# Where three sets of transfers and a run of idle matmuls stand in an edge-attention-expert kernel

## The chip, the cores and the metric

The kernel runs on all 8 cores of one Trainium2 chip. Each core runs the same program and holds all 32 images, its own four first. The metric is the device time of the slowest core in microseconds (us); the number shown for a kernel is the median over its runs.

## The reference

32 colour images of 256 x 256 are turned to gray, filtered with two 3 x 3 Scharr kernels, and the absolute edges are averaged. Each edge image is then a sequence of 256 tokens with 256 channels. It goes through quantised attention (16 heads of 16 channels), a residual with layer norm, a mixture of 16 experts plus two shared ones, and another layer norm.

```python
gray = jnp.einsum('bchw,c->bhw', x, w)[:, None]
edges = jax.lax.conv_general_dilated(gray, scharr, (1, 1), 'SAME', ...)
h = jnp.sqrt(jnp.square(edges)).sum(axis=1) / 2

xq = fake_quant(x, axis=-1)           # scale per channel, over all images and tokens
wq = fake_quant(qkv_w, axis=0)
qkv = xq @ wq.T + qkv_b               # then heads
attn = softmax(einsum(fake_quant(q), fake_quant(k)) * scale)
out = einsum(attn, fake_quant(v))     # q, k, v: one scale each, over the whole tensor
...
return fake_quant(out) @ fake_quant(proj_w, axis=0).T + proj_b
```

A scale over a whole tensor means that no image can be quantised before the last one is known. So each core computes edges, queries, keys and values of all 32 images, and only the last stages work on its own four.

## The kernel before

There are four blocks, one after another, and in each of them five engines run programs of their own that wait on each other by semaphores.

**Convolution** (lines 208 to 480). A turn `i` handles two images, `a` = 0 and 1; there are 16 turns (`HALF`). An image is loaded by SP into `xin[a]`, scaled by ScalarE (`red`, L301), summed to gray by two instructions of VectorE (`grays`, L389 and L392), split into a high part by ScalarE (`high`, L316) and a low part by GpSimd (`low`, L277). TensorE multiplies it with banded matrices (`conv`, L454): 36 matmuls an image, in two halves `k`. ScalarE takes the absolute value (`absx`, L309) and VectorE adds both directions and keeps the maximum (`edges`, L400). Each buffer exists once per `a`. ScalarE's order in a turn is, for each `a`: `red(i + 1, a)`, `high(i + 1, a)`, `absx(i, a)`. So the evacuation of an image stands behind the next image in the same buffer, and TensorE needs both before it can begin that next image.

The banded matrices are made from the nine taps of either filter at the start: ScalarE makes the first row of taps (L327), VectorE adds the others (L358), and both stand ahead of the first gray on their engines.

SP has one list: the taps, images 0 and 1, the five transfers of weights and biases (L224 to L228), then an image each time its buffer's gray is done (`load`, L214), and after turns 0 and 1 a store of the core's own edges (`spill`, L220). VectorE works on the weights beside its turns, through the table `beside`: `maxima` in turn 1, `minima` in turn 2, `weight_scales` in turn 3. GpSimd rounds them from turn 5 on (`weight`). GpSimd also clears and fills buffers of attention at the start: `Tm`, `ext`, two key buffers and three value buffers (L266 to L272).

**Projection to queries, keys and values** (lines 484 to 700). 16 chunks (`NCH`) of two images. TensorE multiplies (L537, L548), ScalarE evacuates queries and keys (L596), VectorE evacuates values and finds extremes (L630 to L648), and SP stores each chunk to `qkv_scratch` (L693 and L695). The value buffers `vt` are two, so VectorE's evacuation of chunk n waits for the store of chunk n - 2. After chunk 2, SP loads the first two images of attention back into the two buffers `raw` (L149).

**Attention** reads `raw` image by image, and then the **projection and experts** follow. Neither is touched, but the memory that the change fills or loads at another place is used there.

`keep_clock` (L65 to L69) issues matmuls whose result nobody reads. It is used between the blocks.

Of the kernel before, what the change touches and what calls it, by code (L numbers as in the profile page):

```python
# [13 lines left out]
P = 128  # L14
B = 32
N = 256
C = 256
KC = C // P
T = B * N
H, D = 16, 16  # L20
G, J = 4, 4
# [43 lines left out]
def keep_clock(nc, count, bank, identb, ints):  # L65


    for _ in range(count):
        nc.tensor.matmul(bank, identb[:, :], ints, start=True, stop=True)  # L69
# [25 lines left out]
def build(nc, x, scharr, qkv_w, qkv_b, qkv_b_col, proj_w, proj_b_col, router_t, e_bias, gate_t, up_t, down_t, out):  # L95
# [10 lines left out]
    with ExitStack() as whole:  # L106
# [11 lines left out]
        pb = keep("proj_bias", [P, KC])  # L118
# [19 lines left out]
        k_place = [keep(f"K{r}", [P, J * G * N], BF16) for r in range(3)]  # L138
# [3 lines left out]
        V = [keep(f"V{r}", [P, 2, H, 32]) for r in range(3)]  # L142
        Tm = keep("neg_max_parts", [P, 2, G, P], BF16)
# [3 lines left out]
        def load(sp, n):  # L147

            sp.dma_start(raw[n % 2][:, :, :], qkv_s[n]).then_inc(s_ld[n % 2], 16)  # L149
# [8 lines left out]
        with ExitStack() as ab:  # L158
# [5 lines left out]
            qb = sb("qkv_bias", [P, 6])  # L164
            vb = sb("v_bias", [P, C])
# [5 lines left out]
            with ExitStack() as st:  # L171
# [4 lines left out]
                w_raw = sb("w_raw", [P, 8, C])  # L176
# [20 lines left out]
                pc = [st.enter_context(nc.psum_tensor(f"pc{a}", [P, 2, N], F32)) for a in range(4)]  # L197
# [8 lines left out]
                HALF = B // 2  # L206

                with nc.Block() as block:
                    @block.sync
                    def _(sp):  # L210
                        def load(b, i, a):

                            sp.wait_ge(s_gray[a], i)
                            sp.dma_start(xin[a][:, :, :, :], x[b]).then_inc(s_x[a], 16)  # L214

                        def spill(i):

                            for k in range(4):
                                sp.wait_ge(s_h[k], i + 1)
                            sp.dma_start(hs[:, :, i * CH:i * CH + CH], hT[:, :, i * CH:i * CH + CH]).then_inc(s_spill, 16)  # L220
                        sp.dma_start(taps[:, :], scharr.rearrange("f o a b -> o (f a b)").broadcast_to([P, 18])).then_inc(s_tap, 16)
                        load(0, 0, 0)
                        load(1, 0, 1)
                        sp.dma_start(w_raw[:, 0:6, :], qkv_w.rearrange("(t p) c -> p t c", p=P)).then_inc(s_w, 16)  # L224
                        sp.dma_start(w_raw[:, 6:8, :], proj_w.rearrange("(t p) c -> p t c", p=P)).then_inc(s_w, 16)
                        sp.dma_start(qb[:, :], qkv_b_col).then_inc(s_w, 16)
                        sp.dma_start(pb[:, :], proj_b_col).then_inc(s_w, 16)
                        sp.dma_start(vb[:, :], qkv_b.rearrange("(o n) -> o n", o=1)[:, 2 * C:3 * C].broadcast_to([P, C])).then_inc(s_w, 16)  # L228

                        def turn(i):  # L230
                            load(i * 2 + 4, i + 2, 0)
                            load(i * 2 + 5, i + 2, 1)
                            if i < OCH:
                                spill(i)
                        load(2, 1, 0)
                        load(3, 1, 1)
                        for i in range(HALF - 2):
                            turn(i)
                        sp.wait_ge(s_spill, 16 * OCH)
                        sp.wait_ge(s_w, 80)  # L240

                    @block.gpsimd
                    def _(pool):
                        nc.gpsimd.memset(diag[:], 0.0).then_inc(s_zero, 1)
                        nc.gpsimd.memset(ident[:], 0.0).then_inc(s_zero, 1)
                        pool.wait_ge(s_zero, 2)

                        pool.wait_ge(s_border, 2)


                        for dy in range(3):
                            nc.gpsimd.affine_select(out=diag[:, dy, :], in_=diag[:, dy, :], compare_op=ALU.not_equal,
                                                    fill=1.0, base=3 - dy, pattern=[[-1, BW]],
                                                    channel_multiplier=1).then_inc(s_diag, 1)
                        nc.gpsimd.affine_select(out=ident[:, :], in_=ident[:, :], compare_op=ALU.not_equal,
                                                fill=1.0, base=0, pattern=[[-1, P]],
                                                channel_multiplier=1).then_inc(s_diag, 1)

                        nc.gpsimd.memset(own[:, :, :], 1.0).then_inc(s_mask, 1)
                        pool.wait_ge(s_mask, 1)  # L260
                        nc.gpsimd.affine_select(out=own[:, :, :], in_=own[:, :, :], compare_op=ALU.is_ge, fill=0.0, base=0,
                                                pattern=[[-D, 2], [-32, J]], channel_multiplier=1).then_inc(s_mask, 1)
                        pool.wait_ge(s_mask, 2)
                        nc.gpsimd.affine_select(out=own[:, :, :], in_=own[:, :, :], compare_op=ALU.is_ge, fill=0.0, base=D - 1,
                                                pattern=[[D, 2], [32, J]], channel_multiplier=-1).then_inc(s_mask, 1)
                        nc.gpsimd.memset(Tm[:, :, :, :], 0.0)  # L266
                        nc.gpsimd.memset(ext[:, :, :], 0.0)
                        for r in range(2):
                            nc.gpsimd.memset(k_place[r][:, G * N:3 * G * N], 0.0)
                        for r in range(3):  # L270
                            nc.gpsimd.memset(V[r][:, :, :, D:D + 1], 1.0)
                            nc.gpsimd.memset(V[r][:, :, :, D + 1:32], 0.0)  # L272

                        def low(i, a):

                            pool.wait_ge(s_gh[a], i + 1)
                            nc.gpsimd.tensor_tensor(gl[a][:, :, :], gray[a][:, :, :], gh[a][:, :, :].bitcast(F32), ALU.subtract).then_inc(s_gl[a], 1)  # L277

                        def weight(t):

                            pool.wait_ge(s_wq, 1)
                            nc.gpsimd.tensor_scalar(w_y[:, t, :], w_raw[:, t, :], winv[:, t:t + 1], MAGIC, ALU.mult, ALU.add).then_inc(s_wi, 1)
                            pool.wait_ge(s_wi, 2 * t + 1)
                            nc.gpsimd.tensor_scalar(w_y[:, t, :], w_y[:, t, :], 1.0, -MAGIC, ALU.mult, ALU.add).then_inc(s_wi, 1)
                            if t < 6:
                                pool.wait_ge(s_wi, 2 * t + 2)
                                nc.gpsimd.tensor_scalar(wdq[:, t, :], w_y[:, t, :], wsc[:, t:t + 1], 0.0, ALU.mult, ALU.add).then_inc(s_wd, 1)
                        for i in range(HALF):
                            for a in range(2):
                                low(i, a)  # L290
                                if 5 <= i < 9:
                                    weight((i - 5) * 2 + a)

                    @block.scalar
                    def _(act):
# [46 lines left out]
                    def _(dve):  # L342
# [80 lines left out]
                                nc.vector.tensor_copy(wT[:, q, :], pW[q][:, :])  # L423


                        beside = {0: masks, 1: maxima, 2: minima, 3: weight_scales, HALF - 6: proj_ints, HALF - 3: transposed}
                        for i in range(HALF):
                            if i + 1 < HALF:
                                grays(i + 1, 0)
# [9 lines left out]
                    def _(pe):  # L439
                        def conv(i, a):  # L440

                            pe.wait_ge(s_gh[a], i + 1)
                            for k in range(KC):
# [15 lines left out]
                                                skip_group_check=True)  # L459
                                last.then_inc(s_conv[m], 1)  # L460

                        pe.wait_ge(s_bh, 1)
                        for i in range(HALF):
                            for a in range(2):
# [16 lines left out]
            with ExitStack() as st:  # L481
# [28 lines left out]
                with nc.Block() as block:  # L510
# [177 lines left out]
                    @block.sync  # L688
                    def _(sp):
                        for n in range(NCH):  # L690
                            a = n % 2
                            sp.wait_ge(s_qk, 4 * n + 4)
                            sp.dma_start(qkv_s[2 * n:2 * n + 2, :, 0:4, :].rearrange("i p m t -> p i m t"), qk[n % QB][:, :, :, :]).then_inc(s_qst[n % QB], 16)  # L693
                            sp.wait_ge(s_vt, 2 * n + 2)
                            sp.dma_start(qkv_s[2 * n:2 * n + 2, :, 4:6, :].rearrange("i p t c -> p i t c"),  # L695
                                         vt[a][:, :, :].rearrange("p (i t) c -> p i t c", i=2)).then_inc(s_vst[a], 16)
                            if n == 2:

                                sp.wait_ge(s_qst[0], 16)
                                sp.wait_ge(s_vst[0], 16)  # L700
                                load(sp, 0)
                                load(sp, 1)


# [1164 lines left out]
```

## Time and profile before

| What | us |
|---|---|
| median of 3 runs | 881.96 |
| lowest and highest of them | 880.27, 935.49 |
| the profiled execution's own time | 881.39 |
| its span on the slowest core | 879.7 |
| TensorE busy in the span | 826.1 (94%) |
| VectorE busy | 682.3 (78%) |
| ScalarE busy | 523.1 (59%) |
| GpSimd busy | 428.9 (49%) |

A matmul counts as busy also while the clock of TensorE is lowered, and matmuls are pipelined, so a busy TensorE is not TensorE at its best. In the views PE is TensorE, DVE is VectorE, ACT is ScalarE, POOL is GpSimd, and SPq is SP's queue of DMA issues. A row of a timeline reads: start, duration, engine, line, operation, output, input, shapes, count, and in brackets how long the engine had been idle before it and who ended that.

### The profile page before, as it was taken

The page shows a single profiled execution, that of the slowest core. Times are in us where ns is not written, and L with a number is a line of the kernel's source. Part 1 is how long each engine was busy: PE and PEld are TensorE (multiplying, and loading weights), DVE is VectorE, ACT ScalarE, POOL GpSimd, SP SyncE. Part 2 cuts the span into 40 slices and gives each one's busy share as a digit, 9 for nine tenths or more (in the row PEclk, how much of TensorE's full clock was granted, in tenths as well). Part 3 has the DMA queues.
Part 4 walks back from the last instruction along what each step waited for, and adds up shares of the span by engine and source line. Part 5 has one row for each costly group of instructions (what it writes and reads, how often), then busy time and mean ns, then how long its engine had stood idle before and what let it go on. Part 6 is the DMA issues. An engine that isn't in the chain of part 4 may idle for free. (4 is left out here: it accounts for less than half of the span.)

```text
span 879.7 us, 19546 instructions; the slowest of 8 cores (870.4 to 879.7 us)
## 1 busy us (share of the span) xinstructions
PE 826.1 (94%) x7399; PEld 531.4 (60%) x7406; DVE 682.3 (78%) x1476; ACT 523.1 (59%) x685; POOL 428.9 (49%) x592
## 2 busy tenths in 40 slices
PE   4999999998999999999999999999999799999996
PEld 4999999787883333333333333333333368888885
DVE  4776666597998999999999999999998444455334
ACT  3445444696960777778887887777778232242221
POOL 4258322254665554477777775654550133323323
PEclk9999999998999999999999999999999999999998
DMA  7755553188782423433432222212200102212421
GB/s 197 230 179 181 184 175 109 56 270 289 279 303 80 141 78 131 139 100 117 133 113 63 69 83 85 85 47 82 85 13 1 50 4 68 61 39 50 89 67 37
DMA packets 30892, 100.32 MB, mean 114 GB/s; under 512 B 4144, under 2 KB 6320, under 8 KB 30672
## 3 DMA queue, kind: packets, MB, share of 16 engines
q1 hardware_dynamic: 30800, 99.08, 35.1%
q8 instruction: 60, 0.98, 0.5%
q14 instruction: 32, 0.26, 0.1%
HBM read 67.54 MB, written 27.33 MB: 108 GB/s over the span
## 5 line engine op out<-in xcount | busy, mean ns | idle before, releaser
L1133 DVE TENSOR_REDUCE neg_max<-pS 128x2 f32<-128x512 f32 x512 | 333.2, 683 | 14.4 <-PE pS L944 6.4
L1076 ACT ACTIVATE probs<-pST,exp_scale 128x1024 f32<-128x1024 f32 x256 | 279.6, 1118 | 97.4 <-PE pST L971 96.9
L1003 PE MATMUL pO<-probs,V 128*32 128x256 f32 x2048 | 163.2, 391 | 1.1 <-ACT ot L1083 1.1
L931 PE MATMUL pS<-K,Q 32*128 32x256 bf16 x516 | 100.6, 273 | 9.3 <-DVE neg_max L1133 3.2
L944 PE MATMUL pS<-K 128*128 128x256 bf16 x508 | 99.0, 277 | 10.7 <-DVE neg_max L1133 6.9
L1378 POOL TENSOR_TENSOR prod_lo<-raw,prod_hi 128x512 fp32r<-128x512 f32 x36 | 46.8, 1300 | 110.8 <-ACT prod_hi L1447 110.8
L971 PE MATMUL pST<-qT,K 32*128 32x256 bf16 x1024 | 100.1, 272 | 0.0
L931 PEld LDWEIGHTS pS<-K,Q 32*128 32x128 bf16 x516 | 30.3, 92 | 111.9 <-DVE neg_max L1133 72.1
L277 POOL TENSOR_TENSOR gray_lo<-gray,gray_hi 128x516 fp32r<-128x516 f32 x32 | 41.7, 1302 | 81.3 <-ACT gray_hi L316 81.3
L1463 ACT ACTIVATE K<-pG 128x512 f32<-128x512 f32 x36 | 21.5, 597 | 98.5 <-PE pG L1552 98.5
L858 POOL TENSOR_SCALAR neg_max_parts<-neg_max 128x16 bf16<-128x16 f32 x64 | 16.6, 260 | 124.0 <-DVE neg_max L1133 124.0
L400 DVE CUSTOM_DVE_ANT_0 edges_T<-gx 128x256 f32<-128x256 f32 x64 | 43.6, 714 | 42.8 <-ACT gx L309 42.6
L1003 PEld LDWEIGHTS pO<-probs,V 128*32 128x32 f32 x2048 | 40.7, 108 | 55.1 <-issue 53.0
L454 PE MATMUL pc<-band_hi,gray_hi 128*128 128x260 f32 x384 | 58.9, 290 | 13.1 <-ACT gray_hi L316 9.8
L944 PEld LDWEIGHTS pS<-K 128*128 128x128 bf16 x508 | 33.7, 97 | 59.8 <-DVE neg_max L1133 59.1
L1787 DVE TENSOR_TENSOR K<-K,weight_of_expert 128x512 f32<-128x512 f32 x30 | 20.8, 692 | 60.9 <-ACT K L1463 60.8
L817 POOL TENSOR_SCALAR raw<-raw,qkv_inv 128x512 f32<-128x512 f32 x94 | 63.9, 688 | 0.1
L674 POOL TENSOR_TENSOR pair_excess<-qk 128x512 f32<-128x512 f32 x32 | 42.2, 1321 | 43.4 <-DVE qkv_neg_min L648 33.5
L316 ACT CAST gray_hi<-gray 128x516 fp32r<-128x516 f32 x32 | 20.0, 624 | 71.2 <-PE pc L454 51.2
L454 PEld LDWEIGHTS pc<-band_hi,gray_hi 128*128 128x128 f32 x384 | 52.3, 193 | 13.2 <-issue 13.2
L454 PE MATMUL pc<-band_lo,gray_hi 128*128 128x260 f32 x384 | 58.4, 289 | 0.0
L454 PE MATMUL pc<-band_hi,gray_lo 128*128 128x260 f32 x384 | 57.9, 288 | 0.0
(292 smaller groups left out, 1852.4 us busy)
## 6 DMA issues: line engine op xcount, KB each, us to landing
xin<-x SPq DMA_DIRECT2D x32, 768.0 KB, 4.4
raw<-qkv_scratch SPq DMA_DIRECT2D x32, 768.0 KB, 5.1
qkv_scratch<-qk SPq DMA_DIRECT2D x16, 1024.0 KB, 4.7
qkv_scratch<-vt SPq DMA_DIRECT2D x16, 512.0 KB, 5.5
weight_of_expert<-expert_weights_scratch SPq DMA_DIRECT2D x30, 256.0 KB, 3.5
K<-Q SPq DMA_DIRECT2D x64, 64.0 KB, 2.0
gate_raw<-gate_t SPq DMA_DIRECT2D x4, 576.0 KB, 6.5
up_raw<-up_t SPq DMA_DIRECT2D x4, 576.0 KB, 6.6
```

Of the source, the lines that this page charges most:

```text
L277: nc.gpsimd.tensor_tensor(gl[a][:, :, :], gray[a][:, :, :], gh[a][:, :, :].bitcast(F32), ALU.subtract).then_inc(s_gl[a], 1)
L400: nc.vector.tensor_tensor_reduce(hT[:, k, i * CH + a * N:i * CH + a * N + N], gx[m][:, 0, :], gx[m][:, 1, :], 1.0, -BIG, ALU.add, ALU.max, ...
L454: last = nc.tensor.matmul(pc[m][:, :, 126 * t:126 * t + 130], x_[a][:, t, k * P + dx:k * P + dx + P], w_[:, dx, :, 2 - 2 * t:132 - 2 * t], ...
L674: nc.gpsimd.tensor_tensor(o, first, second, ALU.subtract).then_inc(s_dif, 1)
L817: nc.gpsimd.tensor_scalar(raw[r][:, 2 * t:2 * t + 2, :], raw[r][:, 2 * t:2 * t + 2, :], qinv[:, t:t + 1], MAGIC, ALU.mult, ALU.add).then_i ...
L931: return nc.tensor.matmul(pS[c % 2][:, qt, :], Q[r][rows, g, qt * P:qt * P + P], K[r][rows, g, :], start=True, stop=True)
L944: last = nc.tensor.matmul(pS[c % 2][:, qt, :], Q_only[head_of(c)][n % 2][:, c // J, qt * P:qt * P + P], K[n % 3][:, c // J, :], start=True ...
L971: return nc.tensor.matmul(pST[h2][:, j, kt, :], K[r][rows, g, kt * P:kt * P + P], qT[r][rows, g, :], start=True, stop=True)
L1003: last = nc.tensor.matmul(pO[32 * j:32 * j + 32, g % 2, :], V[r][:, kt, 8 * (g // 2) + 2 * j + g % 2, :], pr_[g % 2][:, j, kt, :], start=( ...
L1076: nc.scalar.activation(pr_[g % 2][:, 2 * h2:2 * h2 + 2, :, :], pST[h2][:, :, :, :], ACT.Exp, scale=esc[:, 0:1]).then_inc(s_exp, 1)
L1133: nc.vector.tensor_reduce(nm[n % 2][:, :, h], pS[c % 2][:, :, :], AXX, ALU.max, negate=True).then_inc(s_red, 1)
L1378: nc.gpsimd.tensor_tensor(pl[q % 3][:, :], prod[q % 2][:, :], ph[q % 3][:, :].bitcast(F32), ALU.subtract).then_inc(s_plo, 1)
```

## The change

In SP's list of the convolution, image 0's load now stands ahead of the taps. The five transfers of weights and biases become a function, `weights`, that is called after turn 1 of the loop, that is behind the loads of images 0 to 7 and the second spill. In GpSimd's program the clearing of `Tm` moves to the front, with a count on `s_zero`; the fills of key and value buffers become a function `fills(i)`, called at the end of turns 0 to 2; and the rounding of weights begins a turn later. In VectorE's table the three steps on the weights move from turns 1, 2, 3 to 3, 4, 5. TensorE gets twenty idle matmuls on the cleared `Tm` ahead of the convolution. In the second block the load of attention's second image moves from behind chunk 2 to behind chunk 8.

```diff
@@ SP, convolution
+                        load(0, 0, 0)
                         sp.dma_start(taps[:, :], scharr.rearrange(...).broadcast_to([P, 18])).then_inc(s_tap, 16)
-                        load(0, 0, 0)
                         load(1, 0, 1)
-                        sp.dma_start(w_raw[:, 0:6, :], qkv_w.rearrange(...)).then_inc(s_w, 16)
-                        sp.dma_start(w_raw[:, 6:8, :], proj_w.rearrange(...)).then_inc(s_w, 16)
-                        sp.dma_start(qb[:, :], qkv_b_col).then_inc(s_w, 16)
-                        sp.dma_start(pb[:, :], proj_b_col).then_inc(s_w, 16)
-                        sp.dma_start(vb[:, :], qkv_b.rearrange(...)...broadcast_to([P, C])).then_inc(s_w, 16)
+
+                        def weights():
...
                         for i in range(HALF - 2):
                             turn(i)
+                            if i == 1:
+                                weights()
@@ GpSimd, convolution
                         nc.gpsimd.memset(ident[:], 0.0).then_inc(s_zero, 1)
+                        nc.gpsimd.memset(Tm[:, :, :, :], 0.0).then_inc(s_zero, 1)
...
-                        nc.gpsimd.memset(Tm[:, :, :, :], 0.0)
                         nc.gpsimd.memset(ext[:, :, :], 0.0)
-                        for r in range(2):
-                            nc.gpsimd.memset(k_place[r][:, G * N:3 * G * N], 0.0)
-                        for r in range(3):
-                            nc.gpsimd.memset(V[r][:, :, :, D:D + 1], 1.0)
-                            nc.gpsimd.memset(V[r][:, :, :, D + 1:32], 0.0)
+
+                        def fills(i):
+
+                            if i < 2:
+                                nc.gpsimd.memset(k_place[i][:, G * N:3 * G * N], 0.0)
+                            if i < 3:
+                                nc.gpsimd.memset(V[i][:, :, :, D:D + 1], 1.0)
+                                nc.gpsimd.memset(V[i][:, :, :, D + 1:32], 0.0)
...
                                 low(i, a)
-                                if 5 <= i < 9:
-                                    weight((i - 5) * 2 + a)
+                                if 6 <= i < 10:
+                                    weight((i - 6) * 2 + a)
+                            fills(i)
@@ VectorE, convolution
-                        beside = {0: masks, 1: maxima, 2: minima, 3: weight_scales, HALF - 6: proj_ints, HALF - 3: transposed}
+                        beside = {0: masks, 3: maxima, 4: minima, 5: weight_scales, HALF - 6: proj_ints, HALF - 3: transposed}
@@ TensorE, convolution
+                        zeros = Tm[:, :, :, :].rearrange("p q g c -> p (q g c)")
+                        pe.wait_ge(s_zero, 3)
+                        keep_clock(nc, 20, pc[3][:, :, :], zeros[:, 0:P], zeros[:, 0:2 * N])
                         pe.wait_ge(s_bh, 1)
@@ SP, projection to queries, keys and values
                                 load(sp, 0)
+                            if n == 8:
                                 load(sp, 1)
```

## Rows read from the trace of the kernel before

**Rows 1.** The page's first line

```profile
span 879.7 us, 19546 instructions; the slowest of 8 cores (870.4 to 879.7 us)
```

**Rows 2.** Timeline of the first 30 us: ScalarE, VectorE and TensorE

```profile
3.81 1.88 ACT L327 ACTIVATE band<-diag,taps 128x132 f32<-128x132 f32 x6 [1.44 <-POOL ident L255]
4.36 3.32 DVE L358 SCALAR_TENSOR_TENSOR band<-diag,taps,band 128x132 f32<-128x132 f32 x12 [3.11 <-ACT band L327]
...
9.77 1.64 PE L454 MATMUL pc<-band_hi,gray_hi 128*128 128x260 f32 x6 [9.77 <-ACT gray_hi L316]
...
19.38 0.63 ACT L301 ACTIVATE gt<-xin 128x512 f32<-128x512 f32 x1 [5.98 <-DMA xin<-x]
...
23.90 1.40 PE L454 MATMUL pc<-band_hi,gray_hi 128*128 128x260 f32 x6 [3.28 <-DVE cmax L400]
```

**Rows 3.** SP's timeline in the convolution: start and duration of issues

```profile
0.79 0.40 SPq L221 DMA_DIRECT2D taps<-scharr  x1
1.25 0.89 SPq L214 DMA_DIRECT2D xin<-x  x2
...
2.66 1.40 SPq L225 DMA_DIRECT2D w_raw<-proj_w  x1
4.10 0.64 SPq L226 DMA_DIRECT2D qkv_bias<-qkv_b_col  x1
...
5.50 0.81 SPq L228 DMA_DIRECT2D v_bias<-qkv_b  x1
...
38.50 18.75 SPq L214 DMA_DIRECT2D xin<-x  x5
```

**Rows 4.** DMA issues, us to landing: images 0, 1; weights, biases; image 8

```profile
xin<-x SPq DMA_DIRECT2D x1, 768.0 KB, 5.7
...
xin<-x SPq DMA_DIRECT2D x1, 768.0 KB, 7.5
w_raw<-proj_w SPq DMA_DIRECT2D x1, 256.0 KB, 9.5
v_bias<-qkv_b SPq DMA_DIRECT2D x1, 128.0 KB, 11.3
qkv_bias<-qkv_b_col SPq DMA_DIRECT2D x1, 3.0 KB, 9.2
...
xin<-x SPq DMA_DIRECT2D x1, 768.0 KB, 6.5
```

**Rows 5.** Stretches: length, TensorE busy (matmuls), granted clock, DMA share, GB/s

```profile
23.90:27.40 3.50, 3.50 (x17) 0.54 0.50 156
27.60:50.00 22.40, 22.40 (x186) 1.00 0.79 236
```

**Rows 6.** Timelines of cores 1 and 7: image 2's first matmuls

```profile
24.79 0.96 PE L454 MATMUL pc<-band_hi,gray_hi 128*128 128x260 f32 x6 [2.39 <-DVE cmax L400]
...
24.20 1.39 PE L454 MATMUL pc<-band_hi,gray_hi 128*128 128x260 f32 x6 [2.88 <-DVE cmax L400]
```

**Rows 7.** Waits in the second block, cores 6 and 4; attention's loads

```profile
DVE vt L630 <- DMA qkv_scratch<-vt: 6.0, 1, 6.0
...
DVE vt L630 <- DMA qkv_scratch<-vt: 1.8, 1, 1.8
...
L149 SPq DMA_DIRECT2D raw<-qkv_scratch x2: 449/738/1027, 185.9 to 186.4; - x2
...
DMA to landing us min/median/max: 8.5/10.4/12.3
```

**Rows 8.** Timeline: idle matmuls between the first two blocks; GpSimd's clearing

```profile
4.25 0.95 POOL L266 MEMSET neg_max_parts<- 128x1024 bf16 x1
...
160.36 4.26 PE L69 MATMUL pv<-proj_int_T,identb 128*128 128x512 bf16 x19 [1.64 <-PEq L208]
```

**Rows 9.** Timeline: ScalarE takes image 8, TensorE begins it

```profile
45.01 0.64 ACT L301 ACTIVATE gt<-xin 128x512 f32<-128x512 f32 x1
...
51.78 0.89 PE L454 MATMUL pc<-band_hi,gray_hi 128*128 128x260 f32 x6
```

More of the change, by code:

```diff
@@ L220, in spill @@
                             sp.dma_start(hs[:, :, i * CH:i * CH + CH], hT[:, :, i * CH:i * CH + CH]).then_inc(s_spill, 16)
+                        load(0, 0, 0)
                         sp.dma_start(taps[:, :], scharr.rearrange("f o a b -> o (f a b)").broadcast_to([P, 18])).then_inc(s_tap, 16)
-                        load(0, 0, 0)
                         load(1, 0, 1)
-                        sp.dma_start(w_raw[:, 0:6, :], qkv_w.rearrange("(t p) c -> p t c", p=P)).then_inc(s_w, 16)
-                        sp.dma_start(w_raw[:, 6:8, :], proj_w.rearrange("(t p) c -> p t c", p=P)).then_inc(s_w, 16)
-                        sp.dma_start(qb[:, :], qkv_b_col).then_inc(s_w, 16)
-                        sp.dma_start(pb[:, :], proj_b_col).then_inc(s_w, 16)
-                        sp.dma_start(vb[:, :], qkv_b.rearrange("(o n) -> o n", o=1)[:, 2 * C:3 * C].broadcast_to([P, C])).then_inc(s_w, 16)
+                        def weights():
+                            sp.dma_start(w_raw[:, 0:6, :], qkv_w.rearrange("(t p) c -> p t c", p=P)).then_inc(s_w, 16)
+                            sp.dma_start(w_raw[:, 6:8, :], proj_w.rearrange("(t p) c -> p t c", p=P)).then_inc(s_w, 16)
+                            sp.dma_start(qb[:, :], qkv_b_col).then_inc(s_w, 16)
+                            sp.dma_start(pb[:, :], proj_b_col).then_inc(s_w, 16)
+                            sp.dma_start(vb[:, :], qkv_b.rearrange("(o n) -> o n", o=1)[:, 2 * C:3 * C].broadcast_to([P, C])).then_inc(s_w, 16)
                         def turn(i):
```

## The prediction, made before the changed kernel was run

> **What bounds the kernel now.** Read first the page's head: it gives the span of the slowest core, and that the fastest core is 9.3 us shorter [rows 1]. All cores run one program on equal shapes, so this spread is waiting, and the places where cores differ are the places to look at. The second view is the timeline of the first stage, the convolution of 32 images. Its first matmul stands at 9.77; the one after images 0 and 1 starts at 23.90 after 3.28 us of idleness, so TensorE had finished the two images at 20.62 (23.90 - 3.28) [rows 2]. What was late is image 2: ScalarE takes it at 19.38, after 5.98 us of waiting for a DMA [rows 2]. From there to the matmul is a chain of 4.52 us (23.90 - 19.38): gray on two engines, its rounding, then the evacuation and edges of the image before, which stand behind it on ScalarE. I use this 4.52 again below.
>
> The DMA issues and SP's own timeline say why image 2 is late: one SP queue, in order. A 3 KB bias issued at 4.10 needs 9.2 us, because 1 MB of weights lies ahead of it; the value bias, last of the five weight transfers, lands at 16.80 (5.50 + 11.3) [rows 3, 4]. Image 2 is behind all five.
>
> The third view is stretches of TensorE time with the granted clock. After that idle time it stands at 0.54, near the lower of its two levels (1.2 of 2.4 GHz), and 17 matmuls take 3.50 us, 0.206 each; later 186 take 22.40 us, 0.120 each [rows 5]. So the cold stretch costs 17 x 0.086 = 1.5 us. Idle time alone does not do that: core 1 idled 2.39 us and its next six matmuls took 0.96 us, core 7 idled 2.88 and they took 1.39 [rows 6].
>
> After image 2, TensorE runs without a gap, and convolution is bound by it. The next stage, qkv projection, is full on TensorE and VectorE with one hole: VectorE waits 6.0 us for the store of a value buffer on this core, 1.8 on the fastest core [rows 7]. That store queued behind both loads of attention's first two images, which landed 8.5 and 12.3 us after issue [rows 7]. Nothing later depends on the change, so what the two stages lose or gain goes one for one to the end.
>
> **The change part by part**, on the profiled core, against its span of 879.7 us.
>
> *Taps behind image 0.* Image 0 takes the place of the taps, 0.46 us earlier (1.25 - 0.79), and needs 5.7 us, so it lands at 6.49 [rows 3, 4]. The taps were the first transfer and ScalarE started the bands from them at 3.81 [rows 2]. Now 768 KB lie ahead of them. Lower bound: they land with the image, at 6.49. Upper bound: the 3 KB bias landed at 13.30 (4.10 + 9.2), 1.14 us after the weights ahead of it (2.66 + 9.5 = 12.16) [rows 3, 4], so 7.63. I take the middle, 7.1, since both transfers consist of one tiny row per partition but the upper row also had a longer queue. The bands start 3.3 us later (7.1 - 3.81). VectorE makes them until 7.68 (4.36 + 3.32) [rows 2] and only then gray, so gray, rounding and the first matmul all move by that: 9.77 + 3.3 = 13.07. Term: **+3.3**.
>
> *Idle matmuls.* Twenty of them wait for one more memset, which the bands no longer notice: it takes 0.95 us on GpSimd [rows 8], and even if the identity behind it were that much later, taps at 7.1 are later still. On a warm clock 19 such matmuls took 4.26 us, 0.224 each [rows 8]; wholly cold, at the ratio 0.206 to 0.120, 20 take 7.7 us. Begun at about 2.4 us (an estimate: two short memsets and this one), they end by 10.1 at the latest and by 6.9 at the earliest. The first convolution matmul then comes after 3.0 to 6.2 us of idleness, more than the 2.88 that lost the clock [rows 6]. I take a cold start as before, and so no gain; images 0 and 1 need their 10.85 us again (20.62 - 9.77) and end at 23.92. If the clock were held, the cold loss of the first stretch, some 1.5 us by [rows 5], would go. Term: **0** (bound -1.5).
>
> *Image 2 without weights ahead.* Its load is issued when gray of image 0 is done, which is before the first matmul at 13.07. With the 5.7 us of image 0's load and the chain of 4.52 it feeds TensorE by 23.3 at the latest, before 23.92. So the wait of 3.28 goes and with it the cold stretch of 1.5. Term: **-4.8**.
>
> *Weights behind eight images.* What is late next is image 8, now behind the five transfers. Their price in this queue: image 1, issued at about 1.7 (second of the two in the row of 1.25), landed after 7.5, at 9.2; the last of the five landed at 16.80; so 7.6 us [rows 3, 4]. The lower bound is bytes alone: 1.18 MB at the 236 GB/s of the long stretch [rows 5] is 5.0 us. Image 8 was issued at 38.50 and landed after 6.5, at 45.0, and ScalarE took it at 45.01, so it had no slack of its own at the transfer [rows 3, 4, 9]. Its first matmul stands at 51.78 [rows 9]; less the chain of 4.52 it might have landed at 47.26, 2.26 us later. 7.6 against 2.26 leaves a wait of 5.3 us, 5.0 against it 2.7. I take 4.8, near the measured end, as some of the queue's time at the start was the biases' and fewer transfers compete here. At 4.8 the clock is lost again: 1.5 more. Images 9 and later follow at their own pace, as TensorE is late by as much. VectorE's reads of the weights stand behind the gray of image 8 and so never wait. Term: **+6.3** (bounds 2.7 to 6.8).
>
> The Trainium skill, page "DMA: Bandwidth & Descriptors", section "Rules for kernel authors", says that a transfer under 64 KB is mostly overhead and should be merged into a large one. That speaks against this change, which keeps two transfers of 3 and 1 KB ahead of an image. The landing times agree (1.14 us for 3 KB) [rows 3, 4]; by bytes alone the sum would be 3.6 us lower, by the rule it stays.
>
> *Fills and reductions put later.* GpSimd's fills now stand behind its rounding steps in turns 0 to 2. Each key buffer is twice the 0.95 us memset [rows 8], so with the value buffer's fill under 3 us a turn by estimate, while a turn of two images holds 72 matmuls of 0.120, 8.7 us [rows 5]; two rounding steps fit beside. The weights' reductions move to later turns with the same cover. Below nothing is excluded, as TensorE has no gap there to give back (22.40 busy of 22.40 [rows 5]). Without the cover a late rounding would cost up to those 3 us, once or twice. I take **0**.
>
> *Second image six chunks on.* With one load of 768 KB ahead instead of two, the store lands earlier by the spacing of the two landings: issued at 185.9 and 186.4, they landed at 194.4 and 198.7, 4.3 us apart [rows 7]. 6.0 - 4.3 leaves a wait of 1.7. At chunk 8 the other load meets the same traffic and may cost 1.7 too. Both bounds per load: 0 (each then competes with half as much traffic, and core 4 lost just 1.8 to both [rows 7]) and 1.7; I take 1.2, nearer the row of this core. 2.4 in place of 6.0. Term: **-3.6** (bounds -6.0 to -2.6).
>
> Sum: 3.3 + 0 - 4.8 + 6.3 + 0 - 3.6 = **+1.2**: span 880.9. The profiled execution took 881.39 in all, 1.7 outside the span, so 882.6; the median of the runs is 881.96, 0.6 above it. On the other slow cores the terms shift by under a microsecond, so I say **882.6**: no change that can be measured (2% is 17.6 us, about what a measurement of this kernel can tell from none).
>
> **The rivals.**
> *A. Image 8 does not stall.* If the weights cost less than 2.26 us more than the queue has free, the 6.3 goes: 876.3. For it: the DMA share of the long stretch is 0.79, a fifth is free [rows 5]. Against it: 1 MB alone at 236 GB/s is 4.4 us.
> *B. The taps do not wait for image 0.* Then the first matmul comes some 0.4 us earlier than now, not 3.3 later, and the idle matmuls end shortly before it, so the clock holds: 3.7 + 1.5 less, 877.4. Against it: the 3 KB bias that waited for the weights [rows 3, 4]. The Trainium skill, same page, section "Queues, rings and completion order", says that completion is not in order of issue; by that the taps might overtake. No row here shows an overtaking.
> *C. Slower than before, by the store.* The load at chunk 8 meets a VectorE that is already busy all the time, and the wait there is as long as the 6.0 of today while chunk 3's still costs 1.7: 7.7 in place of 2.4, 887.9. It decides once the moved load delays a store by more than 4.3 us. For it: landings of 8.5 us and more in this stage [rows 7]; against it: half the bytes.
> *D. A and the best of the last term together*: 876.3 - 2.4 = 873.9.
>
> **How the numbers follow.** Forecast 0.48, A 0.17, B 0.15, C 0.12, D 0.08. Its own range goes from the sum with the low bounds (wait of 2.7 with no cold stretch, -3.6; the store, -2.4; taps, -0.6: 876.0) to that with the high ones (+0.5, +1.0, +0.5: 884.6). Leaving out D and half of C gives 875 to 887. Every case is within 17.6 us of 881.96, the farthest 8.1 away; so 0.97 for within 2%, 0.02 faster, 0.01 slower, for something that no row shows.
>
> **What would show it.** Right: the first convolution matmul near 13 us, ScalarE's bands at about 7; no wait for image 2; one TensorE wait of 3 to 5 us near 50 us for image 8, with a lowered clock behind it; the value store's wait down to 1 or 2 us near chunk 5 and another near chunk 10. Wrong: a first matmul before 10 us (B), TensorE without a gap through the convolution (A), one long VectorE wait after chunk 8 (C).

## The result and the profile after

The changed kernel took 883.16 us in the median of 22 runs, the kernel before 881.04 in 22 runs beside it: ratio 1.0028 [1.0018, 1.0037]. That is no change by the 2% of the prediction; by its interval it is some 2.5 us slower (0.0028 x 881). The forecast was 882.6, +1.2 us in the span.

The page's first line [rows 1] and, below, the spans of the cores that the argument needs, first of the kernel after:

```profile
span 881.3 us, 19593 instructions; the slowest of 8 cores (876.5 to 881.3 us)
...
core 2: 881.3 us, clock 0.989
...
core 6: 877.6 us, clock 0.994
```

The same two cores in the kernel before:

```profile
core 2: 874.7 us, clock 0.997
...
core 6: 879.7 us, clock 0.991
```

Between these two executions core 6, on which the prediction made its sum, became 2.1 us shorter and core 2 became 6.6 longer. Over the eight cores the mean span went from 876.2 to 878.7, 2.5 us as in the ratio. But which core is the slowest changes from run to run without any edit: leaving out the few runs in which a die stood at a lowered clock, each of the eight was the slowest in 2 to 8 of 29 runs of the kernel before (those beside e1 below) and in 1 to 6 of 20 of the kernel after. From the fastest to the slowest core it was 7.7 us in the mean of the former and 4.6 in the mean of the latter. So the two cores show what a core can meet, and not what the change does to core 6 or core 2.

Timeline of core 2, kernel after, beside [rows 2] and [rows 9] (L335 and L366 make the bands, L309 takes an image, L462 is the convolution's matmul):

```profile
2.31 6.31 PE L69 MATMUL pc<-neg_max_parts 128*128 128x512 bf16 x20 [2.31 <-POOL neg_max_parts L250]
7.68 1.88 ACT L335 ACTIVATE band<-diag,taps 128x132 f32<-128x132 f32 x6 [5.31 <-DMA taps<-scharr]
8.23 3.32 DVE L366 SCALAR_TENSOR_TENSOR band<-diag,taps,band 128x132 f32<-128x132 f32 x12 [6.99 <-ACT band L335]
13.63 1.64 PE L462 MATMUL pc<-band_hi,gray_hi 128*128 128x260 f32 x6 [5.02 <-issue]
17.88 0.63 ACT L309 ACTIVATE gt<-xin 128x512 f32<-128x512 f32 x1 [1.03 <-DMA xin<-x]
...
53.22 0.63 ACT L309 ACTIVATE gt<-xin 128x512 f32<-128x512 f32 x1 [8.67 <-DMA xin<-x]
57.74 1.64 PE L462 MATMUL pc<-band_hi,gray_hi 128*128 128x260 f32 x6 [6.13 <-DVE cmax L408]
```

The idle matmuls end at 8.62; the bands wait for the taps until 7.68, and the first matmul comes at 13.63. Image 2 arrives before TensorE needs it. Image 8 holds TensorE up for 6.13 us, and from ScalarE's taking it to the matmul pass 4.52 us, as for image 2 before.

SP's timeline and the landing times (us after issue) of core 2, beside [rows 3] and [rows 4]:

```profile
37.50 0.61 SPq L226 DMA_DIRECT2D w_raw<-qkv_w  x1
38.16 0.90 SPq L227 DMA_DIRECT2D w_raw<-proj_w  x1
39.10 0.51 SPq L228 DMA_DIRECT2D qkv_bias<-qkv_b_col  x1
...
41.82 0.61 SPq L230 DMA_DIRECT2D v_bias<-qkv_b  x1
42.47 17.15 SPq L214 DMA_DIRECT2D xin<-x  x4
```

```profile
w_raw<-qkv_w SPq DMA_DIRECT2D x1, 768.0 KB, 8.5
...
v_bias<-qkv_b SPq DMA_DIRECT2D x1, 128.0 KB, 8.6
taps<-scharr SPq DMA_DIRECT2D x1, 9.0 KB, 6.3
```

The last of the five lands at 50.4 (41.82 + 8.6), and image 8 is behind it, at 53.2.

Stretches of core 2, with the columns of [rows 5]:

```profile
13.70:20.00 6.30, 6.30 (x30) 0.53 0.81 211
20.20:51.00 30.80, 30.80 (x255) 1.00 0.81 212
51.70:57.60 5.90, 0.00 (x0) 0.68 0.39 128
57.80:61.20 3.40, 3.40 (x18) 0.58 0.58 145
```

Two cold stretches, at the start and behind image 8, with full TensorE work between them. Core 6 differs at the start; its stretches:

```profile
9.50:12.40 2.90, 0.00 (x0) 1.00 0.00 0
12.60:16.00 3.40, 3.40 (x28) 1.00 0.66 231
52.70:56.00 3.30, 3.30 (x15) 0.50 0.37 140
```

There the clock stayed up at the start, and image 8's wait was shorter. On the seven other cores the clock was lost. On five of them the first six matmuls already took 1.43 to 1.64 us. On cores 4 and 5 they took 0.97 and 1.06, and the clock fell about a microsecond later; core 4:

```profile
13.30:14.20 0.90, 0.90 (x8) 1.00 0.18 27
14.30:18.50 4.20, 4.20 (x25) 0.59 0.74 241
```

Waits of core 6 in both blocks, beside [rows 7]:

```profile
PE pc L462 <- DVE cmax L408: 4.8, 1, 4.8
...
DVE vt L641 <- DMA qkv_scratch<-vt: 0.5, 1, 0.5
```

All eight cores: the first matmul came at 12.4 to 13.8 (before 9.8 to 10.8), image 8 was late by 3.0 to 6.1, 4.5 in the mean (before it was not late), and the store's wait was 0 to 1.1 (before 1.8 to 6.0). The second block, from the idle matmuls ahead of it to attention's first matmul, took 107.8 to 108.0 us on every core, against 108.1 to 113.9 before.

### The profile page after: what moved, and what is told of

It reads as the page before. It is cut to its first block and busy times, and to the rows that moved or that the text cites. A ratio compares the mean times of both kernels' runs of the same rounds, so it can differ in the third digit from the quotient of the medians.

```text
span 881.3 us, 19593 instructions; the slowest of 8 cores (876.5 to 881.3 us)
## 1 busy us (share of the span) xinstructions
PE 830.9 (94%) x7426; PEld 531.6 (60%) x7426; DVE 681.6 (77%) x1476; ACT 522.8 (59%) x685; POOL 428.7 (49%) x592
## 5 line engine op out<-in xcount | busy, mean ns | idle before, releaser
L956 PE MATMUL pS<-K 128*128 128x256 bf16 x508 | 99.0, 276 | 10.8 <-DVE neg_max L1145 6.9
L462 PE MATMUL pc<-band_hi,gray_hi 128*128 128x260 f32 x384 | 59.7, 293 | 11.1 <-DVE cmax L408 6.1
L462 PEld LDWEIGHTS pc<-band_hi,gray_hi 128*128 128x128 f32 x384 | 52.9, 196 | 11.8 <-issue 11.8
L462 PE MATMUL pc<-band_lo,gray_hi 128*128 128x260 f32 x384 | 58.7, 289 | 0.0
L462 PE MATMUL pc<-band_hi,gray_lo 128*128 128x260 f32 x384 | 57.6, 286 | 0.1
```

The source lines that it names most:

```text
L462: last = nc.tensor.matmul(pc[m][:, :, 126 * t:126 * t + 130], x_[a][:, t, k * P + dx:k * P + dx + P], w_[:, dx, :, 2 - 2 * t:132 - 2 * t], ...
L956: last = nc.tensor.matmul(pS[c % 2][:, qt, :], Q_only[head_of(c)][n % 2][:, c // J, qt * P:qt * P + P], K[n % 3][:, c // J, :], start=True ...
```

## The experiments

Each ran in five rounds beside the kernel before; a ratio is against that. "After" is the changed kernel.

### 1. Taps first again (e1)

After, with one line put back, so that only the price of the taps behind image 0 goes.

```diff
-                        load(0, 0, 0)
                         sp.dma_start(taps[:, :], ...)
+                        load(0, 0, 0)
```

> The changed kernel with one line put back: the taps are loaded ahead of image 0 again. My theory: the taps queue behind image 0, and that alone makes the first convolution matmul late (13.6 us on the slowest core). So here it starts at 9.4 to 10.8 as before the change, the idle matmuls end less than 2.5 us earlier, so the clock holds and images 0 and 1 take 8.7 us rather than 10.9 to 11.6. The wait for image 8 stays at 3 to 6 us with a cold stretch behind it. Time 877 to 879, ratio to before 0.996 to 0.998. Rival: image 0 itself, or the memory that all cores read at once, sets the start; then the first matmul stays above 12 us and the time at 882 to 884.

880.15 us, ratio 0.9992 [0.9981, 1.0002], 0.0036 below after (3.2 us). The first matmul came at 9.8 to 11.3, so the taps do set the start and not image 0. On all cores it came with a warm clock, and six kept it; on cores 3 and 4 it fell about a microsecond later (stretches at 0.54 and 0.52). But the time was a microsecond above the expectation. Core 1, timeline and waits:

```profile
11.29 0.96 PE L462 MATMUL pc<-band_hi,gray_hi 128*128 128x260 f32 x6 [2.07 <-issue]
```

```profile
PE pc L462 <- DVE cmax L408: 6.6, 1, 6.6
```

Over the cores TensorE ended images 0 to 7 at 46.4 (after: 50.1), 3.8 us earlier, yet began image 8 at 51.8 (after: 54.6), 2.9 earlier: image 8's wait had grown from 4.5 to 5.4 and kept the difference.

### 2. Forty idle matmuls (e2)

```diff
-                        keep_clock(nc, 20, pc[3][:, :, :], ...)
+                        keep_clock(nc, 40, pc[3][:, :, :], ...)
```

> The changed kernel with 40 idle matmuls in place of 20. Theory: the 20 end 4 to 5 us before the convolution begins and the clock falls in between; 40 end at 12.8 to 13.7 us, so the first convolution matmuls are fast and the convolution ends 1.5 to 2.8 us sooner; time 880.5 to 882. Where a core's idle matmuls end after its rounding, it gives up to 0.5 of that back. Rival: matmuls on a zero buffer do not hold the clock, then nothing changes: 883.

883.76 us, 1.0037 [1.0024, 1.005]: the time is that of after. By the time alone one would say that more idle matmuls don't hold the clock. The timeline and the waits of core 1 say otherwise:

```profile
13.47 1.08 PE L462 MATMUL pc<-band_hi,gray_hi 128*128 128x260 f32 x6
```

```profile
PE pc L462 <- DVE cmax L408: 7.1, 1, 7.1
```

The matmuls run into the convolution without a gap, six in 1.08 us against 1.64 on core 2 of after. TensorE ended images 0 to 7 at 48.9, 1.2 us earlier than in after, and began image 8 at 54.5, 0.1 earlier. The gain was there and image 8's wait (5.6 in the mean) took nearly all of it. From the issue of the weights to image 8's matmul it took 18.6 us in after, 19.3 in e1, 19.6 in e2. So in e2, where the weights were issued 1.1 us earlier than in after, they took 1.0 longer; in e1, 3.6 earlier, they took 0.7 longer. Why it takes longer when begun earlier was not tried.

### 3. Biases behind the last image (e3)

My theory had been that the three small transfers were most of the five's price.

```diff
                         def weights():
                             sp.dma_start(w_raw[:, 0:6, :], ...).then_inc(s_w, 16)
                             sp.dma_start(w_raw[:, 6:8, :], ...).then_inc(s_w, 16)
-                            sp.dma_start(qb[:, :], ...)   # and pb, vb
...
                             if i == 1:
                                 weights()
+                        biases()
```

> The changed kernel with the three bias transfers (3, 1 and 128 KB) moved behind the last image; the 1 MB of weights stays ahead of image 8. Theory, from the landings at the start (1.1, 0.9 and 2.6 us apart): the biases are 4.6 of the 7.6 us that the group costs, so the wait for image 8 falls from 3 to 6 us to between 0 and 1.5 us, and no cold stretch follows; time 877 to 879. Rival: the bytes count, the biases are 11% of them; the wait stays at 2.5 us or more and the time at 881 to 883.

881.43 us, 1.0011 [0.9997, 1.0025]. Image 8 was still late by 2.7 to 4.3, 3.8 in the mean; core 6:

```profile
PE pc L466 <- DVE cmax L412: 4.0, 1, 4.0
```

So my theory fell: the three biases cost 0.7 of the 4.5 us, with an uncertainty of some 0.9 by the scatter of the cores, and not 4.6. With the 2.26 us of slack [rows 9] the two weight loads (1.05 MB) cost 6.1 us, an estimate of 173 GB/s; at that rate the biases' 132 KB would be 0.8 us. So the bytes explain what they cost here. A transfer under 64 KB is mostly overhead by the Trainium skill ("DMA: Bandwidth & Descriptors", "Rules for kernel authors"). In this queue no overhead beyond the bytes shows in the 0.7 us of the three together; the 3 KB and 1 KB transfers were not tried without the 128 KB.

### 4. Only attention's load moved (e4)

The kernel before with the last part of the change alone.

```diff
                                 load(sp, 0)
+                            if n == 8:
                                 load(sp, 1)
```

> The kernel before with one part of the change alone: attention's second image is loaded behind chunk 8 rather than behind chunk 2. Theory: the wait of the value evacuation for its store falls from 4.7 to 6.0 us to at most 2 us and none of that size comes behind chunk 8; time 876 to 878.5, ratio 0.995 to 0.997. Rival: the moved load costs behind chunk 8 what it saves at chunk 3; time 880 to 882.

877.36 us, 0.9962 [0.9947, 0.9978], 3.3 us faster. The store's wait is 0 to 1.1 on all cores, and there is no long wait behind chunk 8. Core 1, the slowest:

```profile
DVE vt L630 <- DMA qkv_scratch<-vt: 1.1, 1, 1.1
```

### 5. Only the weights moved (e5)

After with taps first, no idle matmuls, and both loads of attention behind chunk 2 as before.

```diff
-                        load(0, 0, 0)
                         sp.dma_start(taps[:, :], ...)
+                        load(0, 0, 0)
...
-                        keep_clock(nc, 20, pc[3][:, :, :], ...)
...
                                 load(sp, 0)
-                            if n == 8:
                                 load(sp, 1)
```

> The changed kernel with three parts put back: taps ahead of image 0, no idle matmuls, both of attention's loads behind chunk 2. What stays is the weights behind eight images, with the fills and reductions put later. Theory: the wait for image 2 (0 to 3.5 us) and its cold stretch go, and a wait of 4 to 7 us for image 8 with a cold stretch comes, so moving the weights as one group costs 1 to 4 us: time 881 to 884, with the store's wait of 5 to 6 us as before. Rival: the move gains and the late taps alone turned it into a loss; time 876 to 879.

883.94 us, 1.0051 [1.0034, 1.0068]. The start is that of before (9.8 to 11.0), and both waits stand, here on core 4, the slowest:

```profile
PE pc L462 <- DVE cmax L408: 5.9, 1, 5.9
...
DVE vt L638 <- DMA qkv_scratch<-vt: 5.4, 1, 5.4
```

The move of the weights as one block, with the image 2 that it frees and the fills and reductions put later, is a loss by itself, 4.5 us (0.0051 x 880).

### 6. Image 0 first, alone (e7)

The kernel before with only the two lines exchanged: the prediction's +3.3 by itself.

```diff
+                        load(0, 0, 0)
                         sp.dma_start(taps[:, :], ...)
-                        load(0, 0, 0)
```

> The kernel before with one line moved: image 0 is loaded ahead of the taps. Theory: the first matmul moves to 12.5 to 13.7 us, but the wait for image 2 shrinks by as much, and with it the idle time that lost the clock, since image 2 is late anyway behind the weights; time within 1.5 us of before, 878.5 to 881.5. Rival: the late start counts in full, as in the prediction's term of 3.3; time 883 to 884.

879.79 us, 1.0001 [0.9989, 1.0012]. The first matmul came at 12.6 to 14.2, and it cost nothing: image 2, late by up to 3.5 before, was late on no core, and the second block began at 159.0 in the mean as before. The one wait for an image that was left, 0.2 us on core 4, is image 9's. Timeline of core 4:

```profile
12.96 1.64 PE L454 MATMUL pc<-band_hi,gray_hi 128*128 128x260 f32 x6 [12.96 <-ACT gray_hi L316]
...
55.43 0.96 PE L454 MATMUL pc<-band_hi,gray_hi 128*128 128x260 f32 x6 [0.19 <-DVE cmax L400]
```

### 7. The weights in four pieces (e6, e8)

If bytes ahead of one image are what costs, they should be cut up so that each image waits for less than its slack. e6: after with taps first, the weights in four loads of 256 KB, one behind each of images 4 to 7, and the biases behind the last image.

```diff
+                        pieces = [(2 * t, qkv_w[2 * t * P:2 * t * P + 2 * P, :]) for t in range(3)] + [(6, proj_w)]
...
                             load(i * 2 + 4, i + 2, 0)
+                            if i in (0, 1):
+                                piece(2 * i)
                             load(i * 2 + 5, i + 2, 1)
+                            if i in (0, 1):
+                                piece(2 * i + 1)
```

> The changed kernel with taps ahead of image 0, the weights cut into four pieces of 256 KB, one behind each of images 4 to 7, and the biases behind the last image. Theory: each piece delays an image by about 0.9 us against 2.26 us that an image may be late, so no wait over 1.5 us is left in the convolution, the clock holds from the first matmul (10 to 11.3 us) on, and the convolution ends 7 to 10 us earlier than in the changed kernel; time 867 to 872. Rival: the image loads themselves have no room, the delays of the pieces add up and TensorE waits 3 us or more in all; time 875 to 879.

872.99 us, 0.9925 [0.9909, 0.9942], a microsecond above the expectation. Small waits were left, on core 2:

```profile
PE pc L470 <- DVE cmax L416: 1.9, 3, 0.9
...
PE pc L470 <- POOL gray_lo L292: 0.8, 1, 0.8
```

e8 gives each piece a turn of its own, and puts the steps that read the weights later:

```diff
-                            if i in (0, 1):
...
+                            if 2 <= i < 6:
+                                piece(i - 2)
...
-                        beside = {0: masks, 3: maxima, 4: minima, 5: weight_scales, HALF - 6: proj_ints, HALF - 3: transposed}
+                        beside = {0: masks, 6: maxima, 7: minima, 8: weight_scales, HALF - 3: proj_ints, HALF - 1: transposed}
```

> As the kernel with the four pieces, but one piece a turn, in turns 2 to 5, clear of the two spills of edges; the weights' reductions, rounding and transposes move three turns later with them. Theory: an image then waits for one piece in every second load, no delay adds up, and no wait over 0.5 us is left; time 866 to 870, at most 2 below the four pieces close together. Rival: the later transposes or reductions come onto the end of the stage and cost 1 to 3 us there: 869 to 873.

871.11 us, 0.9906 [0.9887, 0.9925], a microsecond above the expectation, and better than both kernels. That it is better than e6 is not clear of noise (the intervals overlap). TensorE waits for no image; core 5, the slowest, in stretches:

```profile
10.90:12.00 1.10, 1.10 (x9) 1.00 0.46 67
12.00:16.00 4.00, 4.00 (x22) 0.57 0.69 238
50.00:150.00 100.00, 99.93 (x824) 1.00 0.53 172
```

The second block began at 153.6 to 156.3 (before 156.6 to 160.6). Not tried: the weights issued from another engine than SP. So whether an image is late because of its place in SP's list, or because all transfers share the DMA engines, is open.

### 8. Two parts of the change again, where nothing waits (e9, e10)

e9 is e8 without the idle matmuls, e10 is e8 with image 0 ahead of the taps.

```diff
-                        keep_clock(nc, 20, pc[3][:, :, :], ...)      # e9
```

```diff
+                        load(0, 0, 0)                                # e10
                         sp.dma_start(taps[:, :], ...)
-                        load(0, 0, 0)
```

> The kernel with one piece of weights a turn, without the twenty idle matmuls. Nothing in its convolution waits any more, so what the idle matmuls give must come out whole. Theory: the first convolution matmul stays at 9.8 to 10.9 us but begins cold, images 0 and 1 take 10.4 to 11.7 us rather than 8.7, and the time is 1.7 to 3 us above the one with them: 872.5 to 874, ratio 0.992 to 0.9945. Rival: no more than 0.5 us, since image 1's rounding is late anyway; ratio below 0.9915.

> The kernel with one piece of weights a turn, with image 0 loaded ahead of the taps. With no later wait to swallow it, the late start must come out whole. Theory: first matmul at 12.4 to 13.7 us, cold again after 3 to 5 us of idleness, so 3 to 3.5 us for the start and 0 to 2.5 for the clock: 874.5 to 877, ratio 0.994 to 0.997. Rival: the swap is as free as it was in the kernel before; ratio within 0.001 of 0.9906.

e9: 874.68 us, 0.9927 [0.9909, 0.9945], 0.0021 above e8 (1.8 us; the intervals overlap). The ratio is as expected, the time 0.7 above. The profile supports it: the second block began 2.3 us later in the mean (156.6, e8 154.4), with the first matmul only 0.4 later (10.6, e8 10.2). The other 1.9 are the clock; core 7:

```profile
12.24 1.64 PE L468 MATMUL pc<-band_hi,gray_hi 128*128 128x260 f32 x6 [12.24 <-ACT gray_hi L330]
```

e10: 875.28 us, 0.9944 [0.9925, 0.9963], 0.0038 above e8, 3.3 us (intervals overlap here too). The first matmul came 2.9 us later in the mean, the second block 4.0; the other 1.1 are the clock, lost on six of the eight cores. So the exchange that cost nothing in e7 costs the whole of its term here, where no later wait takes it in.

## Why the prediction was right, and where it wasn't

The runs give each part a price of its own, beside the prediction's term on core 6: once in the time of the slowest core (ratio times 880), and once by the profiles, in the mean of the eight cores, from where the second block began and how long it took:

| Part | forecast | by the times | by the profiles | from |
|---|---|---|---|---|
| image 0 ahead of the taps | +3.3 | +3.2 | +2.7 | after against e1 |
| idle matmuls | 0 | -1.9 | -0.2 | e1 against e5 (and e4, for the times) |
| weights behind eight images (image 2 and image 8) | +1.5 (-4.8 + 6.3) | +4.5 | +3.8 | e5 |
| attention's second image | -3.6 | -3.3 | -3.7 | e4; by the profiles, the second block of after |
| sum | +1.2 | +2.5 | +2.6 | after |

Each price by the times is uncertain by 1 to 1.5 us, that of the idle matmuls, which is left over from the others, by 2.2; so it is not clear of nothing. The profiles are single executions: the convolution of e4, equal to that of before, ended 0.7 us earlier. A price also depends on what else is there: image 0 ahead of the taps costs nothing in e7, and the idle matmuls save 1.8 by the time in e9.

**Taps behind image 0: right.** The first matmul was forecast at 13.07 and came at 13.3 in the mean, 12.54 on core 6. The taps, forecast at 7.1, landed at 6.4 to 7.8 on the eight cores, 7.2 in the mean; on core 2 at 7.55 (1.25 + 6.3). The term holds only because the weights leave the start: with them there it costs nothing (e7).

**Idle matmuls: right in the mean, the bound on core 6.** They ended at 8.1 to 9.4, inside 6.9 to 10.1, and 3.2 to 5.6 us of idleness followed, inside 3.0 to 6.2. Seven cores lost the clock, core 6 kept it through 3.16 us, so there the bound of -1.5 was the value. The reason was weaker than it looked: the 2.88 that "lost the clock" was read from the first six matmuls of two cores, and it is no limit (last section). Forty of them held the clock on all cores and gained nothing more (e2).

**Image 2 and image 8: right on core 6.** Image 2's wait is gone. Image 8's was forecast at 4.8 with a lowered clock, and measured at 4.8, clock 0.50; the chain of 4.52 held to the hundredth on core 2. With 3.0 to 6.1 on the eight cores, to meet one core's wait to the tenth is luck. One of my reasons for going below 5.3, that part of the price was the biases', fell: they cost about their bytes, 0.7 (e3).

**Fills and reductions: right.** TensorE was busy for 30.80 us of 30.80 with 255 matmuls, 0.121 each, as in [rows 5], and behind image 8 no wait for an image is left on any core.

**The store: right in the mean, mis-sized on core 6.** The wait went from 6.0 to 0.5 there, not to 2.4: the 1.7 from the spacing of two landings and a second wait at chunk 8 were not there. Core 6's second block became 6.1 us shorter (forecast 3.6), and 3.7 is the mean of the cores. In the time of the slowest core it made 3.3.

**The step that failed** is the last of the sum: "On the other slow cores the terms shift by under a microsecond." Image 2's -4.8 was read on a core that waited 3.3 us and lost the clock. The cores' waits were 0.3 to 3.5, 2.2 in the mean, and four of the eight (0, 5, 6 and 7) lost the clock behind it; by these rows the term is about -2.9 in the mean (2.2 + half of 1.5, an estimate). So the weights cost 3.8 by the profiles and 4.5 by the times, and not 1.5. On core 6 the second block began 4.0 us later (forecast 4.8, with a cold start that this core did not have), and as that block itself took 6.1 less, the span became 2.1 shorter, where I had it 1.2 longer. On core 2 the convolution ended 11.2 us later: the late start and 6.1 us behind image 8 counted in full, with 0.3 us of image 2's wait to set against them; its second block gave back 4.4. That these were cores 6 and 2 is chance: the slowest core changes from run to run. The time was met better than the reasons deserve: the weights' term was 2.3 us off by the profiles, of which the other terms took back 0.9, and the median of three runs that the sum started from (881.96) was 0.9 above that of the 22 (881.04).

**The rivals.** A falls: image 8 stalls on every core. B falls: ScalarE had the taps at 6.4 to 7.9 on the eight cores, 3.81 on core 6 before. C falls: no store waited more than 1.1 us, in after or e4. D needs A.

So the change moved little because a gain of 3.3 us in the second block stands against two losses in the first, the weights as one block and image 0 ahead of the taps. e8 keeps the gain without the losses: 871.11.

## What to carry to other kernels

In this queue a bulk transfer delayed the next transfer behind it by about its bytes (e3); moving it only chose which one. So cut it into pieces that fit each turn's slack (e1 to e8: ratio 0.9992 to 0.9906, of which the biases behind the last image are 0.0017 by e3). A gain ahead of a wait for a transfer can be swallowed by that wait, nearly whole in e2, by a quarter in e1: judge such a part in a version without the wait, and read the profile, since the time alone hid it in e2 and e7. Sum a change over all the cores of a profile: the waits differed by some 3 us from core to core and the slowest core changed from run to run, so what one core's row says need not hold for the slowest of the next run.

## What the hardware showed that was not expected

The length of idle time alone does not decide the clock, and the first matmuls behind it do not tell whether it was lost. Ahead of the convolution it was held through 3.16 us on core 6 of after and 3.32 on core 6 of e10, while ahead of image 2 core 7 of the kernel before lost it after 2.88 [rows 6]. On core 5 of the kernel before it fell after only 2.06, less than the 2.39 that core 1 held [rows 6], and not in the idle time but some 1.5 us into the matmuls behind it. On core 5 of e8 it fell after 2.53, 1.1 us into the matmuls (the stretches above). What else decides was not tried. The first matmuls of e10, core 6:

```profile
13.00 0.96 PE L468 MATMUL pc<-band_hi,gray_hi 128*128 128x260 f32 x6 [3.32 <-issue]
```

The same of e8, core 5:

```profile
10.90 0.97 PE L468 MATMUL pc<-band_hi,gray_hi 128*128 128x260 f32 x6 [2.53 <-issue]
```

And of the kernel before, core 5, image 2:

```profile
23.16 0.96 PE L454 MATMUL pc<-band_hi,gray_hi 128*128 128x260 f32 x6 [2.06 <-DVE cmax L400]
...
24.81 1.50 PE L454 MATMUL pc<-band_hi,gray_lo 128*128 128x260 f32 x6
```

And at the very start of a program the column of the granted clock does not tell the whole: core 2 of after, the idle matmuls, in stretches and by the weight loads that stand ahead of each.

```profile
2.40:6.10 3.70, 3.70 (x10) 1.00 0.63 197
6.20:8.60 2.40, 2.40 (x12) 1.00 0.84 282
```

```profile
5.27 0.15 PEld L69 LDWEIGHTS pc<-neg_max_parts 128*128 128x128 bf16 x1 [0.28 <-issue]
5.70 0.15 PEld L69 LDWEIGHTS pc<-neg_max_parts 128*128 128x128 bf16 x1 [0.27 <-issue]
6.08 2.04 PEld L69 LDWEIGHTS pc<-neg_max_parts 128*128 128x128 bf16 x10 [0.23 <-issue]
```

Both stretches read 1.00, but the loads come 0.43 us apart up to 5.70, and then ten of them in 2.04, against 0.224 for such a matmul on a warm clock [rows 8]. (The stretches count 22 matmuls for twenty, since one that reaches over an edge counts too.) In e9, core 7, where no idle matmuls stand ahead, both stretches of the start read 1.00 as well:

```profile
12.30:17.50 5.20, 5.20 (x24) 1.00 0.68 201
17.60:22.00 4.40, 4.40 (x36) 1.00 0.89 281
```

24 matmuls took 5.20 us, and the next 36 took 4.40. I read from the durations that the clock was low at first and that the column did not show it; the cold starts of before, e9 and the like are read from durations for this reason.
